# A gate's sums in four column groups of TensorE, its sigmoids and products two tiles at a time, and GpSimd left out

## The chip, the cores and the metric

One core of one Trainium2 chip. The metric is the device time of one execution, in microseconds (us), as the median of the runs shown.

## The reference

Four small graph networks on one set of 256 nodes with 768 features, one after the other. The part that matters is the first, two rounds of relational convolution and gate:

```python
h = relu(_rgcn(x, W_rel1, W_root1, b1, src, dst, edge_type))
h = _gate(h, query_embs, Wg, bg, Wq, bq)
h = relu(_rgcn(h, W_rel2, W_root2, b2, src, dst, edge_type))
h = _gate(h, query_embs, Wg, bg, Wq, bq)

def _gate(h, q, Wg, bg, Wq, bq):            # B = 8, L = 64 queries, N = 32 nodes, F = 768
    h3 = h.reshape(B, N, F)
    hg = einsum('bnf,gf->bng', h3, Wg[:, :F])
    qg = einsum('blf,gf->blg', q, Wg[:, F:]) + bg
    attn = sigmoid(hg[:, :, None, :] + qg[:, None, :, :])
    qi = einsum('bnlf,blf->bnf', attn, q)
    alpha = sigmoid(einsum('bnf,gf->bng', h3, Wq[:, :F]) + einsum('bnf,gf->bng', qi, Wq[:, F:]) + bq)
    return (alpha * tanh(qi) + (1 - alpha) * h3).reshape(B * N, F)
```

A gate has 8 x 32 x 64 sums hg + qg of 768 features: 128 tiles of 128 rows (4 nodes x 32 queries) and 768 columns. Each goes through a sigmoid, is multiplied by its query and summed over the 64 queries of its node. The rest (two graph attentions, a message network with layer norm) is not touched.

## The kernel before

The engines are programmed by hand, each with its own list of instructions in program order, and semaphores between them. Dense products take fp32 weights as two fp32r parts: a piece of weights (768 KB, two blocks of 128 rows) lands in one of three places of `raw`, ScalarE copies it to `whi` (line 688), VectorE takes the rest to `wlo` (line 959), and TensorE makes three products a block (line 1456). SP loads the pieces in order (line 484), each once the split of the piece three before it is done.

The gate works on "turns", one tile each: `k` is a group of four nodes, `a` one half of the queries. `stack` holds, for two batches `s`, the high and low parts of hg and qg; a matmul of it with the pattern `pat` gives hg + qg for 128 pairs of node and query.

- TensorE, `add_turn` (line 1605): two fp32r matmuls of 384 columns into one of three PSUM places (`SLOTS`), three groups of nodes ahead (`LAG`).
- ScalarE (line 805): the sigmoid, in place in PSUM.
- VectorE (line 1111): the product with the queries (`qrep`), PSUM to SBUF (`prod`).
- GpSimd (line 628): the sum of a group's two halves into `psumm`, which lies in `raw`.
- TensorE, `sum_queries` (line 1617): two plain fp32 matmuls of that with a window of `red`, which sum 32 rows for each of four nodes and add them into four of the 128 rows of two PSUM banks.

After 64 groups, and after 32 of them, ScalarE copies 128 nodes' sums to `qi_in` (`take_qi`, line 799). At the end TensorE transposes `qi_in` (12 transposes, line 1506), ScalarE and VectorE copy it out as `thi` and `tlo` (lines 699, 973), the product for alpha follows (72 matmuls of line 1456, job `al`, weights `al2`), VectorE adds (line 1128), ScalarE takes sigmoid and tanh (lines 823, 819). SP's `gate_loads` brings a batch with eight DMAs of 192 KB: two of hg (line 508), two of qg (line 510), four of queries (line 512). `gate_reload` holds SP's next weights until the tanh has read `qi_in`, since that lies in `raw`.

Of the kernel before, what the change touches and what calls it, by code (L numbers as in the profile page):

```python
# [24 lines left out]
F32 = mybir.dt.float32  # L25
# [7 lines left out]
P = 128  # L33
# [10 lines left out]
SLOTS = 3  # L44
LAG = 3
# [82 lines left out]
RED_W = 2 * P - 4  # L128
# [13 lines left out]
def constants():  # L142
# [3 lines left out]
    for j in range(PAIRS):  # L146
        node = (p[:, None] < 64) & (p[:, None] % 32 == 4 * j + col[None] // 32)
        query = (p[:, None] >= 64) & (p[:, None] % 32 == col[None] % 32)
        c[:, C_PAT + j * P:C_PAT + (j + 1) * P] = node | query
    c[:, C_RED:C_RED + RED_W] = np.arange(RED_W)[None] == P - 4 + p[:, None] // 32  # L150
# [19 lines left out]
def build(nc, d):  # L170

    with ExitStack() as ctx:
# [90 lines left out]
        prod = g(3072, 4, 2, D)  # L263
        psumm = raw[:, 0]
        qi_in = raw.rearrange("p s k f -> p (s k) f")[:, 3:3 + NT]
        qir = g(3072, NT, D)
        xt = g(4608, 2, KB, N)
# [77 lines left out]
        add_done = [sem(f"add_done{s}") for s in range(SLOTS)]  # L345
        sig_done = [sem(f"sig_done{s}") for s in range(SLOTS)]
        mul_done = [sem(f"mul_done{s}") for s in range(SLOTS)]
        sum_done = [sem(f"sum_done{s}") for s in range(2)]
        sum_used = [sem(f"sum_used{s}") for s in range(2)]
# [82 lines left out]

        def turn(name):
            return TJOBS.index("T." + name)
# [16 lines left out]
        def turn_of(k, a):  # L451

            n = 2 * k + a
            return n % SLOTS, (4 * PAIRS - n % SLOTS + SLOTS - 1) // SLOTS, n // SLOTS

        def turns_done(eng, sems, i, l, k, a, more):

            s, per, n = turn_of(k, a)
            reached(eng, sems[s], i, per, 4 * per * l + n + more)

        def slot(k, a):
            s = turn_of(k, a)[0]
            return ps[:, 2 * s:2 * s + 2, 0:HALF]


        @block.sync
        def _(sp):
# [26 lines left out]

            def gate_loads(l):

                hg, qg = d["hg_parts"], d["qg_parts"]
                q = d["L0_gnn_query_embs"].rearrange("b (l a) f -> (b l) a f", a=2)

                def load(b, s):  # L500
                    st = stack[:, s].bitcast(F32)
                    for part in range(2):
                        if isinstance(b, int):
                            v = (ghi, glo)[part][b * NB:(b + 1) * NB, 0].bitcast(F32)
                        else:
                            v = hg[part][bass.ds(b * NB, NB), :]
                        v = v.rearrange("n (a f) -> n a f", a=1)
                        sp.dma_start(st[32 * part:32 * part + 32], v.to_broadcast([NB, 2, D])).then_inc(stack_here[s], 16)
                        v = qg[part][bass.ds(b * L, L), :].rearrange("(a l) f -> l a f", a=2)
                        sp.dma_start(st[64 + 32 * part:96 + 32 * part], v).then_inc(stack_here[s], 16)  # L510
                    for k in range(4):
                        sp.dma_start(qrep[32 * k:32 * k + 32, s], q[bass.ds(b * HL, HL)]).then_inc(qrep_here[s], 16)
# [8 lines left out]
                for s in range(2):  # L521
                    load(s, s)
# [3 lines left out]
                with sp.Fori(1, B // 2) as i:  # L526
                    for s in range(2):
# [18 lines left out]
            weights(0, unit("a.al2") + 1)  # L546
            gate_loads(0)
            gate_reload(0)
            weights(unit("b.rel0"), unit("b.al2") + 1)
# [27 lines left out]
        def _(pool):  # L577
# [40 lines left out]
            for l in range(2):  # L618
                store_low_parts(2 + l, d["hg_parts"][1])

                def gate_sums(i):
                    for k in range(2 * PAIRS):
                        s = k % 2
                        turns_done(pool, mul_done, i, l, k, 0, 1)
                        turns_done(pool, mul_done, i, l, k, 1, 1)

# [1260 lines left out]
```

## Time and profile before

| | |
|---|---|
| median of 3 runs | 1248.87 us (1247.39 to 1256.87) |
| the profiled execution | 1246.6 us, of which the span is 1244.8 us |
| granted TensorE clock, mean | 0.965 of full |
| TensorE matmul busy | 1124.5 us (90%) |
| VectorE busy | 814.3 us (65%) |
| ScalarE busy | 562.6 us (45%) |
| GpSimd busy | 424.9 us (34%) |

The profile is of one execution. Busy times are unions of the records of an engine; matmul records overlap, since they are pipelined, so the time that one costs is read from the distance of two starts. The gates fill 221 to 361 us and 481 to 620 us of the span.

### The profile page before, as it was taken

Reading aid. Unit: us, or ns where it says so; the run is one execution under the profiler, and the core shown is the slowest. Engines: PE = TensorE matmul, PEld = TensorE weight load, DVE = VectorE, ACT = ScalarE, POOL = GpSimd, SP = SyncE. Lnnn points to the kernel's source line nnn. Section 1 sums busy time; section 2 is a strip of 40 time slices with the busy share of each in tenths; the row PEclk is TensorE's granted clock in tenths of the full one; section 3 lists DMA queues with packets and bytes.
Section 4 is the critical chain, followed back from the end, with each engine's and each line's share of the span. In section 5 each row is a group of like instructions: output and inputs, shape, how many; then the busy total and the mean of one; then the engine's idle time right before and its main releaser. Section 6 shows DMA issues by size and latency. Waiting matters only on the chain.

```text
span 1244.8 us, 16582 instructions
## 1 busy us (share of the span) xinstructions
PE 1124.5 (90%) x5556; PEld 942.4 (76%) x5556; DVE 814.3 (65%) x1240; ACT 562.6 (45%) x644; POOL 424.9 (34%) x311
## 2 busy tenths in 40 slices
PE   5778999899999998999998889879979997999995
PEld 3458988666769977767697879779959996666785
DVE  7995634899956427999774554554436757888455
ACT  2234324677744326777632324444212334555341
POOL 3420000688940003989700057750010004555000
PEclk9999999899999998999999889899899998999998
DMA  6427444533324527444042226004298657888340
GB/s 206 128 71 274 133 150 160 142 92 84 82 75 148 184 76 202 102 102 102 1 146 83 80 65 178 3 13 155 75 7 164 204 182 221 286 277 277 132 127 26
DMA packets 74050, 162.35 MB, mean 130 GB/s; under 512 B 26018, under 2 KB 31856, under 8 KB 73840
## 3 DMA queue, kind: packets, MB, share of 16 engines
q1 hardware_dynamic: 44704, 121.10, 32.1%
q0 software_dynamic: 8912, 33.96, 9.1%
q10 hardware_dynamic: 20368, 6.39, 4.7%
q8 instruction: 44, 0.72, 0.2%
q14 instruction: 22, 0.18, 0.0%
HBM read 151.85 MB, written 8.18 MB: 129 GB/s over the span
## 4 chain that ended last, share of the span: by engine, by line
PE 76%; DVE 10%; ACT 5%; DMA 3%; issue 3%; POOL 1%; SPq 1%; ACTq 0%; DVEq 0%; POOLq 0%
PE ps L1456 32%; PE ps L1617 12%; PE ps L1787 7%; PE ps L1605 7%; PE ps L1725 4%; PE ps L1516 3%; PE ps L1589 2%; PE ps L1679 2%; PE ps L1777 2%; PE ps L1506 1%; DMA G<-in_L_gnn_query_embs 1%; DMA raw<-in_weights 1%; DVE wlo L959 1%; ACT thi L699 1%; PE ps L1488 1%
## 5 line engine op out<-in xcount | busy, mean ns | idle before, releaser
L959 DVE TENSOR_TENSOR wlo<-raw,whi 128x1536 fp32r<-128x1536 f32 x108 | 189.3, 1758 | 163.8 <-ACT whi L688 162.6
L688 ACT ACTIVATE whi<-raw 128x1536 fp32r<-128x1536 f32 x108 | 160.4, 1487 | 215.8 <-PE ps L1456 187.9
L1111 DVE TENSOR_TENSOR G<-ps,G 128x768 f32<-128x768 f32 x256 | 241.5, 957 | 20.9 <-ACT ps L805 10.9
L628 POOL TENSOR_TENSOR raw<-G 128x768 f32<-128x768 f32 x128 | 233.2, 1823 | 59.3 <-DVE G L1111 30.2
L805 ACT ACTIVATE ps<-ps 128x768 f32<-128x768 f32 x256 | 203.2, 795 | 59.8 <-PE ps L1605 59.5
L1605 PE MATMUL ps<-R 128*128 128x384 f32 x512 | 204.2, 483 | 10.7 <-DVE G L1111 7.9
L1617 PE MATMUL ps<-raw,cst 128*128 128x384 f32 x512 | 208.0, 490 | 2.7 <-ACT raw L799 1.4
L1456 PE MATMUL ps<-whi,thi 128*128 128x384 f32 x672 | 173.7, 339 | 16.6 <-DVE tlo L973 9.4
L1456 PE MATMUL ps<-wlo,thi 128*128 128x384 f32 x672 | 172.2, 337 | 0.0
L1456 PE MATMUL ps<-whi,tlo 128*128 128x384 f32 x672 | 172.1, 337 | 0.0
L1605 PEld LDWEIGHTS ps<-R 128*128 128x128 f32 x512 | 97.6, 194 | 81.5 <-DVE G L1111 11.4
L1456 PEld LDWEIGHTS ps<-whi,thi 128*128 128x128 f32 x672 | 121.6, 190 | 20.7 <-issue 17.3
L1456 PEld LDWEIGHTS ps<-wlo,thi 128*128 128x128 f32 x672 | 122.8, 190 | 0.0
L1456 PEld LDWEIGHTS ps<-whi,tlo 128*128 128x128 f32 x672 | 122.7, 190 | 0.0
L1787 PE MATMUL ps<-G,R 128*128 128x384 f32 (+1 forms) x276 | 100.4, 487 | 0.2 <-ACT G L922 0.2
L1617 PEld LDWEIGHTS ps<-raw,cst 128*128 128x128 f32 x512 | 91.0, 190 | 10.4 <-POOL raw L628 5.3
L922 ACT ACTIVATE G<-G,codes 128x770 f32<-128x770 f32 x69 | 64.6, 937 | 51.9 <-PE ps L1787 47.5
L1456 PE MATMUL ps<-whi,R 128*128 128x384 f32 x384 | 85.0, 342 | 3.0 <-DVE R L1328 2.3
L644 POOL DMA_INDIRECT slots<-codes,G x66 | 79.3, 1201 | 20.1 <-issue 20.1
L1516 PE MATMUL ps<-G 128*128 128x384 bf16 x264 | 56.2, 341 | 22.9 <-DVE G L1022 22.9
L1456 PEld LDWEIGHTS ps<-whi,R 128*128 128x128 f32 x384 | 70.0, 191 | 3.7 <-issue 2.6
L614 POOL DMA_DIRECT2D hg_parts<-R x2 | 1.5, 726 | 205.4 <-DVE R L1064 205.4
(202 smaller groups left out, 1378.2 us busy)
## 6 DMA issues: line engine op xcount, KB each, us to landing
raw<-in_weights SPq DMA_DIRECT2D x108, 768.0 KB, 4.4
G<-in_L_gnn_query_embs SPq DMA_DIRECT2D x64, 192.0 KB, 5.0
R<-qg_parts SPq DMA_DIRECT2D x32, 192.0 KB, 3.8
R<-hg_parts SPq DMA_DIRECT2D x24, 192.0 KB, 2.9
G<-slot_dst SPq DMA_DIRECT2D x23, 192.0 KB, 4.8
G<-in_edge_attr_T SPq DMA_DIRECT2D x22, 147.0 KB
G<-in_query_T SPq DMA_DIRECT2D x2, 768.0 KB, 5.0
qg_parts<-R ACTq DMA_DIRECT2D x2, 768.0 KB, 6.6
```

The costliest lines, as they stand in the source:

```text
L628: pool.tensor_tensor(psumm[:, s], prod[:, k % 4, 0], prod[:, k % 4, 1], ALU.add).then_inc(sum_done[s], 1)
L644: pool.indirect_dma_start(d["slots"], to, slots[:, e], None).then_inc(slots_sent, 16)
L688: act.activation(whi[:, p % PIECES], raw[:, p % PIECES], ACT.Copy).then_inc(w_hi, 1)
L805: act.activation(slot(k, a), slot(k, a), ACT.Sigmoid).then_inc(sig_done[turn_of(k, a)[0]], 1)
L922: act.activation(m32[:, n % 2], gsum[:, n % 2], ACT.Relu, scale=slots[:, n, 2:3]).then_inc(m32_here, 1)
L959: dve.tensor_tensor(wlo[:, p % PIECES], raw[:, p % PIECES], whi[:, p % PIECES], ALU.subtract).then_inc(w_lo, 1)
L1111: dve.tensor_tensor(two(prod[:, k % 4, a]), slot(k, a), two(qrep[:, s, a]), ALU.mult).then_inc(mul_done[turn_of(k, a)[0]], 1)
L1456: ins = pe.matmul(o[h], lhs[:, t * P:(t + 1) * P], w[:, i, kk, h * HALF:(h + 1) * HALF], start=first, stop=last)
L1516: ins = pe.matmul(rows(j, t)[:, h, :], oh[:, k, t * P:(t + 1) * P], oh[:, k, N + h * HALF:N + (h + 1) * HALF], start=start, stop=stop)
L1605: ins = pe.matmul(slot(k, a)[:, h], pat[:, k % PAIRS, :], stack[:, s, a, h * HALF:(h + 1) * HALF], start=True, stop=True)
L1617: ins = pe.matmul(ps[:, 6 + h, 0:HALF], red[:, P - 4 - at:2 * P - 4 - at], psumm[:, k % 2, h * HALF:(h + 1) * HALF], start=at == 0, stop=a ...
L1787: ins = pe.matmul(ps[:, bass.ds((q >> 1) * 2 + (4 * (j % 2) + h), 1), 0:w], hot, m32[:, n % 2, h * HALF:h * HALF + w], start=False, stop=F ...
```

## The change

A "double" `z` is two tiles: the same half of the queries for two groups of four nodes (64 in a gate). TensorE adds both into three PSUM banks, ScalarE takes one sigmoid of 1536 elements to one of six SBUF places (`turned_queries`), VectorE multiplies it there in place, with the queries broadcast over the two tiles. GpSimd has no part. For every two doubles TensorE sums four tiles, each in its own column group of 32: a matmul with 32 columns of `red` writes 32 of the 128 PSUM rows. The rows of the sums are then in another order (`pat` is changed to fit): the transposed copies put it right for the product (`in_node_order`), and eight small DMAs from `qi_in` to `qi_rows` put it right for the tanh. The queries' parts of the first two batches are loaded ahead of the weights of hg (`first_queries`). At the end ScalarE and VectorE each copy one half of the last sums, the first tile is transposed before the last sum, and some matmuls without use (`fill`) stand in TensorE's waits.

The diff, cut to its core:

```diff
-SLOTS = 3
-LAG = 3
+COLS = 4
+DOUBLES = PAIRS
+SUMS = DOUBLES // 2
+TURNED = 6
+LEAD = 4
@@ buffers
-        prod = g(3072, 4, 2, D)
-        psumm = raw[:, 0]
-        qi_in = raw.rearrange("p s k f -> p (s k) f")[:, 3:3 + NT]
+        turned_queries = [g(3072 + 2 * D * n, 2, D) for n in range(4)] + [raw[:, 0], raw[:, 1]]
+        qi_in = raw[:, 2]
+        qi_rows = g(4608, NT, D)
+        def double(z):
+            return ps[:, 4 - 3 * (z % 2):7 - 3 * (z % 2), :].rearrange("p b c -> p (b c)")
+        gate_sums = [ps[:, 0, 0:HALF], ps[:, 7, 0:HALF]]
+        def what(z):
+            b, n = z // DOUBLES, z % DOUBLES
+            return b, n // 4, n // 2 % 2, n % 2
@@ SP
+            def first_queries(l):
+                ready(sp, "qg1")
+                sp.wait_ge(hi_stored, 16 * 2)
+                sp.wait_ge(lo_stored, 16 * 2)
+                if l:
+                    sp.wait_ge(add_done, B * DOUBLES * l)
+                for b in range(2):
+                    for part in range(2):
+                        load_queries(b, part)
-                with sp.Fori(1, B // 2) as i:
-                    for s in range(2):
-                        turns_done(sp, add_done, i - 1, l, PAIRS * s + PAIRS - 1, 1, 1)
-                        turns_done(sp, mul_done, i - 1, l, PAIRS * s + PAIRS - 1, 1, 1)
-                        load(i * 2 + s, s)
+                for b in range(2, B):
+                    read = DOUBLES * (B * l + b - 1)
+                    sp.wait_ge(add_done, read)
+                    sp.wait_ge(mul_done, read)
+                    load(b)
             def gate_reload(l):
+                for t in range(NT):
+                    sp.wait_ge(red_took, 2 * NT * l + 2 * t + 2)
+                    if t == 0:
+                        sp.wait_ge(sum_done, B * SUMS * (l + 1))
+                    for c in range(COLS):
+                        sp.dma_start(qi_rows[c:P:COLS, t], qi_in[c * P // COLS:(c + 1) * P // COLS, t]).then_inc(qi_here, 16)
                 ready(sp, "T." + "ab"[l] + ".qi")
-                sp.wait_ge(al_here, 3 * l + 1)
+                sp.wait_ge(qi_here, 16 * NT * COLS * (l + 1))
-            weights(0, unit("a.al2") + 1)
+            weights(0, unit("a.hg"))
+            first_queries(0)
+            weights(unit("a.hg"), unit("a.al2") + 1)
@@ GpSimd
-                        pool.tensor_tensor(psumm[:, s], prod[:, k % 4, 0], prod[:, k % 4, 1], ALU.add).then_inc(sum_done[s], 1)
@@ ScalarE
+                    act.wait_ge(sum_done, B * SUMS * l + B * SUMS // NT * (t + 1))
+                    for h in range(NT - t):
+                        act.activation(two(qi_in[:, t])[:, h], gate_sums[h], ACT.Copy).then_inc(red_took, 1)
-                            act.activation(slot(k, a), slot(k, a), ACT.Sigmoid).then_inc(sig_done[turn_of(k, a)[0]], 1)
+                for z in range(B * DOUBLES):
+                    act.wait_ge(add_done, B * DOUBLES * l + z + 1)
+                    if z == TURNED - 2:
+                        act.wait_ge(w_lo, PIECES * (unit(L_ + ".al2") + 1))
+                    if z >= TURNED:
+                        act.wait_ge(sum_done, B * SUMS * l + (z - TURNED) // 2 + 1)
+                    act.activation(turned_queries[z % TURNED].rearrange("p e f -> p (e f)"), double(z), ACT.Sigmoid).then_inc(sig_done, 1)
+                    if z == B * DOUBLES // NT + LEAD:
+                        take_qi(0)
                 take_qi(1)
-                act.activation(qir, qi_in, ACT.Tanh).then_inc(al_here, 1)
+                act.wait_ge(qi_here, 16 * NT * COLS * (l + 1))
+                act.activation(qir, qi_rows, ACT.Tanh).then_inc(al_here, 1)
@@ VectorE
-                            dve.tensor_tensor(two(prod[:, k % 4, a]), slot(k, a), two(qrep[:, s, a]),
-                                              ALU.mult).then_inc(mul_done[turn_of(k, a)[0]], 1)
+                for z in range(B * DOUBLES):
+                    b, _, a, _ = what(z)
+                    if z % DOUBLES == 0:
+                        dve.wait_ge(qrep_here[b % 2], 64 * (B // 2 * l + b // 2 + 1))
+                    dve.wait_ge(sig_done, B * DOUBLES * l + z + 1)
+                    t = turned_queries[z % TURNED]
+                    dve.tensor_tensor(t, t, qrep[:, b % 2, a:a + 1, :].to_broadcast([P, 2, D]), ALU.mult).then_inc(mul_done, 1)
+                dve.wait_ge(sum_done, B * SUMS * (l + 1))
+                dve.tensor_copy(two(qi_in[:, 1])[:, 1], gate_sums[1]).then_inc(red_took, 1)
@@ TensorE
+                def add_turn(z):
+                    b, half, a, e = what(z)
+                    if z % DOUBLES == 0:
+                        pe.wait_ge(stack_here[b % 2], 64 * (B // 2 * l + b // 2 + 1))
+                    if z >= 2:
+                        pe.wait_ge(sig_done, B * DOUBLES * l + z - 1)
+                    o = double(z)
+                    for u in range(2):
+                        for f, to in ((0, 512), (512, D)) if u == 0 else ((0, 256), (256, D)):
+                            ins = pe.matmul(o[:, u * D + f:u * D + to], pat[:, COLS * half + 2 * e + u, :],
+                                            stack[:, b % 2, a, f:to], start=True, stop=True)
+                    ins.then_inc(add_done, 1)
+                def sum_queries(n):
+                    b, half, a, _ = what(2 * n)
+                    at = P // COLS // 4 * (b % 4) + 4 * half
+                    first, last = n % (B * SUMS // NT) == 0, n % (B * SUMS // NT) == B * SUMS // NT - 1
+                    pe.wait_ge(mul_done, B * DOUBLES * l + 2 * n + 2)
+                    if first and n:
+                        pe.wait_ge(red_took, 2 * NT * l + 2)
+                    for h in range(2):
+                        for c in range(COLS):
+                            ins = pe.matmul(gate_sums[h][c * P // COLS:(c + 1) * P // COLS],
+                                            red[:, P // COLS - 4 - at:2 * P // COLS - 4 - at],
+                                            turned_queries[(2 * n + c // 2) % TURNED][:, c % 2, h * HALF:(h + 1) * HALF], start=first, stop=last)
+                    ins.then_inc(sum_done, 1)
+                def fill(times):
+                    for _ in range(times):
+                        pe.matmul(double(1)[:, 0:HALF], sel[:, 0, :], bias[:, 0:HALF], start=True, stop=True)
+                add_turn(0)
+                wait_taken(pe, L_ + ".al1")
+                for z in range(1, LEAD):
+                    add_turn(z)
+                for n in range(B * SUMS):
+                    for z in (2 * n + LEAD, 2 * n + LEAD + 1):
+                        if z < B * DOUBLES:
+                            add_turn(z)
+                    if n == B * SUMS - 1:
+                        pe.wait_ge(sig_done, B * DOUBLES * (l + 1))
+                        turn_tile(L_ + ".qi", 0)
+                        fill(4)
+                    sum_queries(n)
+                fill(5)
+                turn_tile(L_ + ".qi", 1)
                 product(unit(L_ + ".al2"), L_ + ".al", turned(L_ + ".qi"), True, True)
```

## Rows read from the trace of the kernel before

**Rows 1.** The page: the span, and the chain that ended last, by engine.
```profile
span 1244.8 us, 16582 instructions
PE 76%; DVE 10%; ACT 5%; DMA 3%; issue 3%; POOL 1%; SPq 1%; ACTq 0%; DVEq 0%; POOLq 0%
```

**Rows 2.** The chain in the first gate: start us, us, what.
```profile
231.74 0.65 PE ps L1617 x2
232.39 0.35 PE ps L1605 x2
```

**Rows 3.** The timeline of the first gate's steady part: start us, us, instructions.
```profile
284.24 5.94 DVE L1111 TENSOR_TENSOR G<-ps,G 128x768 f32<-128x768 f32 x6
```

**Rows 4.** Groups by line and shape of VectorE, ScalarE, GpSimd: count, busy us, mean ns.
```profile
L1111 DVE TENSOR_TENSOR G<-ps,G 128x768 f32<-128x768 f32 x256 | 241.5, 957 | 20.9 <-ACT ps L805 10.9 <-DMA G<-in_L_gnn_query_embs 0.8
L959 DVE TENSOR_TENSOR wlo<-raw,whi 128x1536 fp32r<-128x1536 f32 x108 | 189.3, 1758 | 163.8 <-ACT whi L688 162.6 <-DVE R L1064 0.3 <-DVE tlo L971 0.2
...
L805 ACT ACTIVATE ps<-ps 128x768 f32<-128x768 f32 x256 | 203.2, 795 | 59.8 <-PE ps L1605 59.5
...
L885 ACT ACTIVATE G<-ps 128x1536 f32<-128x1536 f32 x5 | 7.3, 1451 | 8.1 <-PE ps L1715 7.7 <-ACT G L863 0.4
...
L628 POOL TENSOR_TENSOR raw<-G 128x768 f32<-128x768 f32 x128 | 233.2, 1823 | 59.3 <-DVE G L1111 30.2 <-PE ps L1617 24.9 <-issue 0.2
```

**Rows 5.** Stretches: length, PE, PEld, DVE, ACT, POOL busy us (count), PEclk, DMA share, GB/s.
```profile
221.00:230.00 9.00, 5.17 (x15) 3.64 (x16) 6.77 (x8) 5.97 (x9) 2.87 (x2) 0.71 0.96 228
...
270.00:290.00 20.00, 19.67 (x80) 14.17 (x79) 18.97 (x21) 15.46 (x21) 18.34 (x11) 1.00 0.30 80
```

**Rows 6.** Groups by line and shape of TensorE, matmuls and weight loads.
```profile
L1617 PE MATMUL ps<-raw,cst 128*128 128x384 f32 x512 | 208.0, 490 | 2.7 <-ACT raw L799 1.4 <-POOL raw L628 1.1
L1605 PE MATMUL ps<-R 128*128 128x384 f32 x512 | 204.2, 483 | 10.7 <-DVE G L1111 7.9 <-DMA R<-qg_parts 1.5 <-DVE tmp L983 1.1
...
L1605 PEld LDWEIGHTS ps<-R 128*128 128x128 f32 x512 | 97.6, 194 | 81.5 <-DVE G L1111 11.4 <-issue 6.7 <-ACT tmp L707 3.1
```

**Rows 7.** The timeline of the first gate's start.
```profile
216.09 1.90 SPq L512 DMA_DIRECT2D G<-in_L_gnn_query_embs  x4
...
220.91 1.48 ACT L688 ACTIVATE whi<-raw 128x1536 fp32r<-128x1536 f32 x1
...
222.42 1.76 DVE L959 TENSOR_TENSOR wlo<-raw,whi 128x1536 fp32r<-128x1536 f32 x1 [1.26 <-ACT whi L688]
224.95 2.69 DVE L1111 TENSOR_TENSOR G<-ps,G 128x768 f32<-128x768 f32 x3 [0.77 <-DMA G<-in_L_gnn_query_embs]
```

**Rows 8.** The timeline of the first gate's end.
```profile
349.91 5.94 DVE L1111 TENSOR_TENSOR G<-ps,G 128x768 f32<-128x768 f32 x6
...
358.38 1.56 PE L1617 MATMUL ps<-raw,cst 128*128 128x384 f32 x4 [0.21 <-POOL raw L628]
...
361.07 1.29 PEld L1506 LDWEIGHTS ps<-cst,raw 128*128 128x128 f32 x12 [1.75 <-issue]
361.11 1.50 PE L1506 MATMUL ps<-cst,raw 128*128 128x128 f32 x12 [1.16 <-ACT raw L799]
...
363.74 0.59 PE L1456 MATMUL ps<-whi,thi 128*128 128x384 f32 x2 [1.13 <-DVE tlo L973]
```

**Rows 9.** DMA issues of the first gate: KB each, median us to landing.
```profile
G<-in_L_gnn_query_embs SPq DMA_DIRECT2D x32, 192.0 KB, 4.9
```

**Rows 10.** The chain after the first gate: start us, us, what.
```profile
366.53 6.87 DMA raw<-in_weights
...
376.63 0.96 DVE tmp L1128
```

**Rows 11.** The timeline of the second gate: its first product, and the first matmul behind it.
```profile
484.22 2.69 DVE L1111 TENSOR_TENSOR G<-ps,G 128x768 f32<-128x768 f32 x3
...
622.70 0.59 PE L1456 MATMUL ps<-whi,thi 128*128 128x384 f32 x2 [1.13 <-DVE tlo L973]
```

More of the change, by code:

```diff
@@ L127 @@
 C_RED = C_ID + P
-RED_W = 2 * P - 4
+RED_W = 2 * P // COLS - 4
 C_IOTA = C_RED + RED_W
@@ L344, in build @@
         qrep_here = [sem(f"qrep_here{s}") for s in range(2)]
[L345 to L349, printed above, removed]
+        add_done = sem("add_done")
+        sig_done = sem("sig_done")
+        mul_done = sem("mul_done")
+        sum_done = sem("sum_done")
+        qi_here = sem("qi_here")
         red_took = sem("red_took")
@@ L619, in _ @@
                 store_low_parts(2 + l, d["hg_parts"][1])
[L621 to L625, printed above, removed]
-                        reached(pool, sum_used[s], i, 8, 32 * l + k // 2)
-                        pool.tensor_tensor(psumm[:, s], prod[:, k % 4, 0], prod[:, k % 4, 1], ALU.add).then_inc(sum_done[s], 1)
-                gate_sums(0)
-                with pool.Fori(1, B // 2) as i:
-                    gate_sums(i)
             for n, name in enumerate(att_names):
@@ L1594, in _ @@
                 plain(L_ + ".al1", L_ + ".h", "bq")
-                wait_taken(pe, L_ + ".al1")
-                def add_turn(i, k, a):
-                    s = k // PAIRS
-                    if k % PAIRS + a == 0:
-                        pe.wait_ge(stack_here[s], i * 64 + (256 * l + 64))
-                    turns_done(pe, mul_done, i, l, k, a, 0)
-                    for h in range(2):
-                        ins = pe.matmul(slot(k, a)[:, h], pat[:, k % PAIRS, :], stack[:, s, a, h * HALF:(h + 1) * HALF], start=True, stop=True)
-                    ins.then_inc(add_done[turn_of(k, a)[0]], 1)
@@ L1622, in gate_steps @@
-                def gate_steps(i, last):
-                    for k in range(2 * PAIRS):
-                        for a in range(2):
-                            if k + LAG < 2 * PAIRS:
-                                add_turn(i, k + LAG, a)
-                            elif not last:
-                                add_turn(i + 1, k + LAG - 2 * PAIRS, a)
-                            sum_queries(i, k, a)
-                for k in range(LAG):
-                    for a in range(2):
-                        add_turn(0, k, a)
@@ L1634, in _ @@
-                for i in range(B // 2):
-                    gate_steps(i, i == B // 2 - 1)
-                for s in range(SLOTS):
-                    pe.wait_ge(mul_done[s], 4 * (l + 1) * turn_of(s // 2, s % 2)[1])
-                pe.wait_ge(red_took, NT * (l + 1))
-                turn_rows(L_ + ".qi")
+                wait_taken(pe, L_ + ".hg")
+                def add_turn(z):
[10 more added lines that the diff above has]
+                    ins.then_inc(add_done, 1)
```

116 lines of the change are left out of this document (42 added, 74 removed).

## Prediction

> **What bounds the kernel now.** I read the chain that ended last first: TensorE holds 76% of the span [rows 1]. The change touches only the two gates, so the next view is the chain inside the first gate. There the steady part is one repeated pair: two halves of a sum (0.65 us) and two halves of an addition (0.35 us) [rows 2]. That is 1.00 us for one turn of 768 elements, and TensorE waits for nobody. Where the reader should look next is how close the others are. VectorE makes six products in 5.94 us, 0.99 us each, of which 0.957 us is the instruction and 0.033 us the gap [rows 3, 4]. GpSimd adds two turns in 1.823 us of 2.0 us. ScalarE needs 0.795 us of 1.0 [rows 4]. So TensorE and VectorE are bounds within some per cent of each other, at a full granted clock [rows 5]: what helps TensorE alone gains nothing here, and what is gained is decided by the slower of the two afterwards.
>
> The two kinds of TensorE work differ. Line 1605 has one record for each matmul of the source (512 for 2 gates x 128 turns x 2 halves). Line 1617 has 512 records where the source has 256 matmuls (2 gates x 64 pairs x 2 halves) [rows 6]: a matmul of plain fp32 is two passes, one after the other, 0.65 / 2 = 0.325 us each for 384 columns, while an fp32r one of 384 columns is one pass of 0.175 us [rows 2].
>
> **The change part by part.** I count by "double" (two turns, 1536 elements a partition; 64 in a gate, 128 in the kernel). Before, a double costs 1.99 us.
>
> VectorE: two products of 0.957 us become one of 1536 elements with both inputs in SBUF. The nearest row is the weight split of the same size and places, 1.758 us [rows 4]; with the gap of 0.033 us a double takes 1.79 us. I take it as it stands; the bounds are 1.79 and 1.98 (as slow as two).
>
> ScalarE: two sigmoids of 0.795 us become one of 1536 elements, PSUM to SBUF. The copy of the same shape and places took 1.451 us [rows 4]. With two PSUM places, one place needs 1.45 for its sigmoid, 0.70 for its addition and some 0.2 us for each handover, 2.55 us, so the two places give a double every 1.3 us. ScalarE stays below VectorE. Its fifth sigmoid also waits for the last weight split, since it writes into the weights' raw buffer; that split ends at 224.18 us, before the fifth is due. Halfway it makes two extra copies (under 0.6 us each); it runs four doubles ahead, so they are covered, and TensorE's seventeenth sum, which waits for them, is covered by six SBUF places.
>
> GpSimd: its 128 additions go. They ended no long wait in the steady part, so by themselves they are worth nothing there; at the gate's end they are on the path.
>
> TensorE, additions: still 1536 columns of fp32r for a double, cut 512 + 256: 0.70 us by [rows 2]. Same cost.
>
> TensorE, sums: this is the unknown. For two doubles there were 4 fp32 matmuls = 8 passes = 2.6 us. Now there are 8 matmuls (2 halves x 4 column groups) = 16 passes, each with only 32 weight columns and its own moving data. No row of this trace has matmuls on different column groups. Let S be the time of those 16 passes. If the four groups run fully beside each other, S = 4 x 0.325 = 1.3 us; if they don't at all, S = 16 x 0.325 = 5.2 us. TensorE then needs 2 x 0.70 + S for two doubles, VectorE 2 x 1.79 = 3.58. So VectorE sets the pace as long as S is under 2.18 us, an overlap factor of 2.4 out of 4; with S = 2.6 us (a factor of 2) the pace is as it was. I take S under 2.18 us: each group has its own weights, its own output partitions and its own input, which is what the change needs to be able to overlap at all, and anything from 2.4 to 4 gives the same time. The issue of instructions isn't a limit: 48 loads and matmuls for two doubles, and the transposes show a load and a matmul every 0.108 us [rows 8], so 24 x 0.108 = 2.6 of 3.58 us.
>
> The Trainium skill ("TensorE: Matmul & The Clock Gate", Part 3, the table of measured speedups) gives 2.38 for three column groups of 32 columns; at that factor S would be 5.2 / 2.38 = 2.2 us, an estimate from that page, just at the point where VectorE still sets the pace. Nothing in this trace shows it, and the page does not speak of fp32's double passes.
>
> The gate's start: the first product waits until 224.95 us for query data issued from 216.09 us [rows 7]. The change puts four of sixteen loads (first query parts) ahead of the weights of hg, so SP issues 1.3 us less in front of them. But VectorE still has the last weight split until 222.42 + 1.76 = 224.18 us, and the first sigmoid ends at 220.91 + 1.48 + 1.45 = 223.8 us. First product: 224.2 instead of 224.95 us, 0.75 us gained. The moved loads stand in the weight stream, 4 x 192 KB, as much as one piece of weights; weights are loaded three pieces ahead, so I cost them at nothing (at most 3 us per gate if that lead isn't there).
>
> The middle: 64 x 1.79 = 114.6 us, so the last product ends at 338.8 us; before at 349.91 + 5.94 = 355.85 us [rows 8]. The reload of the stack for the next batch is released by the last product of the batch before the last, and its first addition is wanted four doubles (7.2 us) later. Four issues of some 0.5 us and a landing of up to 4.9 us [rows 9] make 6.9 us, and after that VectorE has another 4.7 us before it runs dry: hidden, with less spare than the rest.
>
> The end: before, from the last product to the first matmul of the al product 363.74 - 355.85 = 7.9 us pass, with GpSimd's last two additions in them. After: last sum 1.7 us (the middle of 1.3 and 2.2), copies by ScalarE and VectorE at once 0.7, handovers 0.4, then the transposes and the first copies, 363.74 - 361.11 = 2.63 us, less the six transposes of the first tile made earlier, 6 x 0.108 = 0.65 [rows 8]. Sum 4.8 us, the al product starts at 343.6 us: 20.1 us earlier. What is late next is the reload of weights. Before, the second piece lands at 373.40 us, and its two splits end just when the sum of al is taken at 376.63 us [rows 10]. After, the copies end at 341.3; SP issues four reordering copies (0.6 us each, 2.5 us), they land some 2.6 us later, then two pieces of weights need 7.6 us and their splits 3.3 us: 357.4 us. That is 19.2 us before 376.63. The second gate repeats the first (484.22 to 622.70 us, 138.5 us, against 138.8) [rows 11]. Together 2 x 19.2 = 38.4 us off the profiled execution's 1246.6 us: 1208 us. The median of the runs shown is 2.3 us above that execution, so 1210 us.
>
> **The rivals.** *Same-group passes serialise (about no change).* The two passes of one fp32 matmul use the same column group, one after the other, and TensorE starts its matmuls in the order of the program. Then the second pass of one matmul can overlap only with the first pass of the next: 16 passes take 9 steps, S = 2.9 us, factor 1.8. TensorE sets the pace. From the second product (227.8 us) on there are 58 additions left at 0.70 and 32 sums at 2.9: 133.4 us, to 361.2; with 3.1 us of end, 364.3 against 363.74 before. Where TensorE changes between 128 and 32 columns, a weight load (0.19 us [rows 6]) may stand uncovered, 64 times: up to 12 us a gate. So 1249 to 1275 us. For it speaks that the two passes do follow each other in [rows 2]. The same page of the Trainium skill, Part 3, says that matmuls are strictly in order in start and end, which is the rule that speaks against this change; this trace agrees in that no matmul overtakes another.
>
> *The column groups don't overlap (slower).* Each 32-column matmul costs as much as one of 128 columns, and twice as many are made. S = 5.2 us: 227.8 + 58 x 0.70 + 32 x 5.2 = 434.8, + 3.1 = 437.9 against 363.74 us, 74 us a gate, 1395 us. It decides as soon as the overlap factor is under 1.8. For it: no row of this trace has one matmul streaming beside another. Against it: the groups share nothing but the array.
>
> *Between.* S from 2.2 to 2.6 us (factor 2 to 2.4): 3.6 to 4.0 us for two doubles, 1212 to 1236 us.
>
> The granted clock could fall while TensorE waits for VectorE; in the start of the gate, with TensorE idle for 3 us at a stretch, it was 0.71, and in the steady part 1.00 [rows 5]. With S under 2.18 TensorE works 2.7 to 3.5 of 3.58 us and is never idle for longer than 0.9 us, so I put this inside the rivals.
>
> **How the numbers follow.** VectorE's pace 0.52; between 0.08; serial passes 0.25, half of it within 1% and half slower; no overlap 0.15. The prediction is the likeliest case, 1210 us; its own range is 1203 (the end costs nothing more than the smallest rows) to 1216 (moved loads not hidden). The range of 8 in 10 takes in the between case and the serial one: 1203 to 1275 us; 1395 us stays outside. One per cent, 12.5 us, is about what a measurement of this kernel can tell from no change: faster 0.60, same 0.14, slower 0.26.
>
> **What would show it.** Right: VectorE's product once every 1.79 us at 1758 ns, with next to no idle time, the chain in the gates through VectorE, sixteen passes of line 1617's successor started in under 2.2 us, first product to al product 119 us. Wrong: the chain still through TensorE's sums; passes that start 0.325 us apart throughout (no overlap), or in steps where the second pass of one group starts with the first of the next (serial). A landing of the stack or of the reordered rows that ends VectorE's idle time would make me wrong in the size only.

## The result, and the profile after

The changed kernel takes 1199.37 us in the median of 5 runs (1195.43 to 1207.15), the kernel before 1253.67 us with the runs made beside it. The ratio is 0.957, 95% interval 0.953 to 0.9615. The profiled execution is the slowest of the five, 1207.15 us with a span of 1205.2 us. So the change is faster, more than forecast, and the time lies 4 us below the forecast's range (1203 to 1275 us).

Cut both spans at the same four events: VectorE's first product of a gate and its addition for alpha (line 1128 before, 1139 after). The stretches of before, then of after (length, busy us of each engine with counts, PEclk, DMA share, GB/s):

```profile
0.00:224.95 224.95, 189.24 (x1020) 153.81 (x1020) 151.45 (x335) 77.24 (x87) 34.63 (x37) 0.99 0.51 163
224.95:376.63 151.68, 145.84 (x592) 106.23 (x593) 127.77 (x135) 106.85 (x133) 116.61 (x64) 0.98 0.33 89
376.63:484.22 107.59, 100.43 (x540) 92.18 (x538) 49.43 (x39) 40.16 (x37) 0.72 (x1) 1.00 0.51 160
484.22:635.80 151.58, 145.84 (x594) 106.54 (x595) 129.66 (x136) 107.04 (x134) 116.63 (x64) 0.98 0.35 90
635.80:1244.80 609.00, 543.13 (x2814) 483.59 (x2812) 355.95 (x599) 231.33 (x254) 156.30 (x145) 0.94 0.50 133
```
```profile
0.00:223.91 223.91, 190.15 (x1023) 154.38 (x1024) 151.33 (x336) 76.97 (x86) 34.16 (x37) 0.99 0.51 165
223.91:350.66 126.75, 117.50 (x870) 69.99 (x869) 114.52 (x72) 94.84 (x72) 0.00 (x0) 0.99 0.40 107
350.66:461.14 110.48, 102.68 (x529) 93.92 (x528) 49.40 (x40) 39.98 (x36) 0.72 (x1) 0.95 0.52 164
461.14:586.99 125.85, 115.53 (x865) 68.19 (x864) 116.28 (x73) 94.72 (x72) 0.00 (x0) 1.00 0.41 108
586.99:1205.20 618.21, 550.26 (x2806) 489.40 (x2804) 356.37 (x599) 231.27 (x254) 155.39 (x145) 0.92 0.46 132
```

The gates give 24.9 and 25.7 us. The stretch between them is 2.9 us longer and the untouched rest 9.2 us, both at a lower granted clock than before (0.95 against 1.00, and 0.92 against 0.94). In the gate the bound has changed from TensorE to VectorE. The chain of after, 205 to 360 us, by line (line 1125 is VectorE's product):

```profile
by line: DVE G L1125 44.1%; DVE raw L1125 20.5%; PE ps L1467 10.3%; issue 6.8%; DMA raw<-in_weights 3.7%; DMA G<-raw 2.4%; SPq L562 2.3%; ACT whi L708 1.9%; DVE tmp L1145 1.2%; DVE G L1143 1.2%; PE ps L1636 1.0%; DVE wlo L976 0.9%; DVE tmp 
```

The steady part on the timeline (answering [rows 2, 3]; line 1636 makes the sums, line 1622 the additions), and two lines further on:

```profile
282.20 0.19 PEld L1636 LDWEIGHTS ps<-G,cst 128*32 128x32 f32 x8 [1.99 <-issue]
282.24 1.50 PE L1636 MATMUL ps<-G,cst 128*32 128x384 f32 x16 [1.70 <-ACT raw L820]
282.56 0.15 PEld L1636 LDWEIGHTS ps<-G,cst 128*32 128x32 f32 x4 [0.17 <-issue]
282.88 0.16 PEld L1636 LDWEIGHTS ps<-G,cst 128*32 128x32 f32 x4 [0.17 <-issue]
283.66 1.67 PE L1622 MATMUL ps<-R 128*128 128x512 f32 x8
...
285.26 1.50 PE L1636 MATMUL ps<-raw,cst 128*32 128x384 f32 x16
...
303.98 6.78 DVE L1125 TENSOR_TENSOR G<-G 128x1536 f32<-128x1536 f32 x4
310.66 1.78 DVE L1125 TENSOR_TENSOR raw<-raw,G 128x1536 f32<-128x1536 f32 x1
```

The sixteen passes of the sums take 1.50 us, with weight loads in fours 0.32 us apart: four column groups stream at once, and S is the 1.3 us of full overlap (4 x 0.325) and 0.2 us more. From the sums' start to the additions' start pass 1.42 us (282.24 to 283.66), from there to the next sums 1.60 (285.26): TensorE needs 3.02 us for two doubles, where the forecast's sum had 2.7, and VectorE needs 3.34, so TensorE is only a tenth behind the bound. VectorE starts four products at 303.98 and the next at 310.66: 1.670 us each, though one is recorded with 1.767 us:

```profile
L1125 DVE TENSOR_TENSOR G<-G x88: 1752/1768/1783, 223.9 to 566.2; 128x1536 f32<-128x1536 f32 x88
```

From its first product's start to its last product's end a gate takes 106.9 us (223.91 to 330.79) against 130.9 before.

### The profile page after: what moved, and what is told of

It reads as the page before. It is cut to its first block, busy times and chain, and to the rows that moved or that the text cites. A ratio compares the mean times of both kernels' runs of the same rounds, so it can differ in the third digit from the quotient of the medians.

```text
span 1205.2 us, 16535 instructions
## 1 busy us (share of the span) xinstructions
PE 1076.1 (89%) x6086; PEld 875.9 (73%) x6086; DVE 787.9 (65%) x1114; ACT 537.8 (45%) x518; POOL 190.3 (16%) x183
## 4 chain that ended last, share of the span: by engine, by line
PE 61%; DVE 27%; ACT 4%; issue 3%; DMA 3%; SPq 1%; POOL 0%; ACTq 0%; DVEq 0%
PE ps L1467 34%; DVE G L1125 11%; PE ps L1806 7%; DVE raw L1125 5%; PE ps L1744 4%; PE ps L1531 3%; PE ps L1698 3%; PE ps L1604 3%; PE ps L1796 2%; PE ps L1521 1%; PE ps L1685 1%; DVE wlo L976 1%; DMA raw<-in_weights 1%; PE ps L1720 1%; DVE G L1038 1%
## 5 line engine op out<-in xcount | busy, mean ns | idle before, releaser
L1125 DVE TENSOR_TENSOR G<-G 128x1536 f32<-128x1536 f32 x88 | 149.0, 1767 | 0.0
L828 ACT ACTIVATE G<-ps 128x1536 f32<-128x1536 f32 x88 | 123.2, 1452 | 19.9 <-PE ps L1622 19.9
L1622 PEld LDWEIGHTS ps<-R 128*128 128x128 f32 x512 | 78.7, 190 | 55.0 <-issue 30.8
L1622 PE MATMUL ps<-R 128*128 128x512 f32 (+1 forms) x512 | 110.5, 357 | 5.4 <-ACT G L828 4.5
L664 POOL DMA_INDIRECT slots<-codes,G x66 | 78.5, 1189 | 20.1 <-issue 20.1
L1636 PE MATMUL ps<-G,cst 128*32 128x384 f32 x704 | 65.9, 492 | 12.6 <-DVE G L1125 9.1
L1125 DVE TENSOR_TENSOR raw<-raw,G 128x1536 f32<-128x1536 f32 x40 | 68.7, 1767 | 0.0
L1806 PEld LDWEIGHTS ps<-G,R 128*128 128x128 f32 x276 | 51.7, 191 | 20.1 <-issue 1.9
L828 ACT ACTIVATE raw<-ps 128x1536 f32<-128x1536 f32 x40 | 56.0, 1453 | 7.9 <-PE ps L1622 7.9
```

The lines of the kernel that those rows point to most:

```text
L664: pool.indirect_dma_start(d["slots"], to, slots[:, e], None).then_inc(slots_sent, 16)
L828: act.activation(turned_queries[z % TURNED].rearrange("p e f -> p (e f)"), double(z), ACT.Sigmoid).then_inc(sig_done, 1)
L1125: dve.tensor_tensor(t, t, qrep[:, b % 2, a:a + 1, :].to_broadcast([P, 2, D]), ALU.mult).then_inc(mul_done, 1)
L1622: ins = pe.matmul(o[:, u * D + f:u * D + to], pat[:, COLS * half + 2 * e + u, :], stack[:, b % 2, a, f:to], start=True, stop=True)
L1636: ins = pe.matmul(gate_sums[h][c * P // COLS:(c + 1) * P // COLS], red[:, P // COLS - 4 - at:2 * P // COLS - 4 - at], turned_queries[(2 * ...
L1806: ins = pe.matmul(ps[:, bass.ds((q >> 1) * 2 + (4 * (j % 2) + h), 1), 0:w], hot, m32[:, n % 2, h * HALF:h * HALF + w], start=False, stop=F ...
```

## The experiments

The table gives, for each profile, the first gate's and the second's time from first to last product, from there to the addition for alpha, the stretch between the gates, and the rest; the ratio with its interval where several runs were timed (each against the kernel before on the same chip). Apart from the first row, one without a ratio rests on a single execution.

| kernel | products | end | between | rest | span | ratio |
|---|---|---|---|---|---|---|
| before | 130.9, 130.6 | 20.8, 21.0 | 107.6 | 609.0 | 1244.8 | |
| changed | 106.9, 106.9 | 19.9, 19.0 | 110.5 | 618.2 | 1205.2 | 0.957 (0.953 to 0.9615) |
| changed again | 106.9, 106.9 | 19.9, 19.3 | 109.8 | 610.0 | 1195.6 | 0.956 (0.952 to 0.961) |
| changed, third | 106.9, 106.9 | 19.6, 19.2 | 107.7 | 617.2 | 1201.7 | 0.961 (0.957 to 0.965) |
| one group | 210.1, 210.7 | 31.4, 31.3 | 109.4 | 619.2 | 1436.2 | |
| two groups | 135.5, 135.5 | 22.2, 22.6 | 109.8 | 622.8 | 1271.6 | |
| by group | 106.9, 106.9 | 20.1, 19.9 | 109.8 | 606.0 | 1193.3 | |
| one-tile products | 111.3, 111.3 | 19.9, 19.4 | 109.0 | 625.5 | 1221.3 | 0.972 (0.968 to 0.977) |
| products from PSUM | 139.1, 139.5 | 20.1, 21.0 | 109.5 | 612.5 | 1265.6 | |
| before, fewer sums | 119.5, 119.6 | 20.4, 23.8 | 108.2 | 621.0 | 1237.7 | |
| GpSimd's share | 119.8, 125.9 | 20.7, 19.2 | 107.7 | 617.7 | 1235.5 | 0.984 (0.978 to 0.991) |
| no fill | 106.9, 106.9 | 20.0, 19.7 | 110.1 | 619.6 | 1206.9 | 0.959 (0.955 to 0.963) |
| old loads | 106.9, 106.9 | 20.0, 19.6 | 111.2 | 622.7 | 1212.1 | 0.958 (0.953 to 0.962) |
| longer fill | 106.9, 106.9 | 18.7, 19.0 | 107.4 | 615.0 | 1197.9 | 0.955 (0.951 to 0.960) |
| two queues | 106.9, 106.9 | 17.9, 17.5 | 107.4 | 619.9 | 1200.0 | 0.952 (0.948 to 0.956) |
| two queues, again | 106.9, 106.9 | 17.9, 18.5 | 107.4 | 622.1 | 1204.1 | 0.958 (0.954 to 0.962) |
| weights first | 106.9, 106.9 | 18.3, 20.8 | 108.9 | 618.0 | 1203.1 | 0.959 (0.953 to 0.964) |
| both reloads | 106.9, 106.9 | 17.5, 20.6 | 107.6 | 620.3 | 1203.6 | 0.960 (0.955 to 0.965) |

**What the column groups are worth.** Sums in one group:

```diff
-gate_sums[h][c * P // COLS:(c + 1) * P // COLS], ... start=first, stop=last
+gate_sums[h][0:P // COLS], ... start=first and c == 0, stop=last and c == COLS - 1
```


> All sums go to the first column group of 32; same number and shape of matmuls, and the four tiles' sums land in one another's rows. Theory that the groups stream beside each other: without that the 16 passes take 5.2 us instead of 1.5, TensorE sets the pace at 6.6 us for two doubles, and from first to last product of a gate about 205 us pass instead of 107: some 1395 us. Rival, that the 32-column form is cheap by itself (few weights to load, few rows to write): the passes still start closer than 0.325 us and the time stays under 1250 us.

Measured 1438.2 us, 210 us from first to last product. In two groups (`c % 2` in place of `c`, the first two with start, the last two with stop):

> The four tiles' sums go to two column groups. Theory of free overlap of groups: 16 passes in 8 steps of 0.325, 2.6 us; TensorE needs 1.4 + 2.6 = 4.0 us for two doubles, 128 us from first to last product, about 1242 us. Theory that the two passes of one matmul hold up the next group's start (order in pairs): 12 steps or more, 3.9 us, 170 us a gate, 1325 us.

Measured 1273.6 us, 135.5 us. The sums of two doubles with the additions around them, first with one group, then with two (the loads are shown in part):

```profile
282.15 1.67 PE L1622 MATMUL ps<-R 128*128 128x512 f32 x8
283.75 5.35 PE L1636 MATMUL ps<-raw,cst 128*32 128x384 f32 x16
284.10 0.11 PEld L1636 LDWEIGHTS ps<-raw,cst 128*32 128x32 f32 x1 [0.21 <-issue]
284.42 0.11 PEld L1636 LDWEIGHTS ps<-raw,cst 128*32 128x32 f32 x1 [0.21 <-issue]
...
289.02 1.67 PE L1622 MATMUL ps<-R 128*128 128x512 f32 x8
```
```profile
282.10 1.67 PE L1622 MATMUL ps<-R 128*128 128x512 f32 x8
283.69 2.77 PE L1636 MATMUL ps<-G,cst 128*32 128x384 f32 x16
284.04 0.12 PEld L1636 LDWEIGHTS ps<-G,cst 128*32 128x32 f32 x2 [0.21 <-issue]
284.37 0.12 PEld L1636 LDWEIGHTS ps<-G,cst 128*32 128x32 f32 x2 [0.21 <-issue]
...
286.40 1.67 PE L1622 MATMUL ps<-R 128*128 128x512 f32 x8
```

The step is 0.32 us in all three; it starts one pass with one group, two with two, four with four. A 32-column pass is not cheaper than a 128-column one (0.325 us [rows 2]). TensorE's work for two doubles, from one start of the additions to the next, takes 6.87 us with one group (282.15 to 289.02) and 4.30 with two (282.10 to 286.40). The passes alone would make 1.40 + 5.2 and 1.40 + 2.6, so some 0.3 us are over each time: 0.2 between the additions and the sums, 0.1 on the way back. Before the change TensorE alternated between the same two kinds of work at one width, and a turn took its four passes' 1.00 us [rows 2]. So about 0.15 us for each change between 128 and 32 columns is the likely reading, an estimate; no run isolates it.

**Whether the order of passes matters.**

```diff
-for h in range(2):
-    for c in range(COLS):
+for c in range(COLS):
+    for h in range(2):
```


> Same matmuls, but the two halves of a tile follow each other, so neighbours in the program use the same column group. Theory that TensorE starts matmuls in the order of the program: only neighbours of different groups overlap; four passes of a group in a row, 13 steps of 0.325, S = 4.2 us, TensorE sets the pace at 5.6 us for two doubles, 180 us a gate, 1345 us. Rival, that passes are taken out of order where their group is free: S stays 1.5 us and the time at 1200 us.

```profile
282.16 0.86 PEld L1636 LDWEIGHTS ps<-G,cst 128*32 128x32 f32 x16 [1.99 <-issue]
282.19 1.52 PE L1636 MATMUL ps<-G,cst 128*32 128x384 f32 x16 [1.70 <-ACT raw L820]
```

The sixteen passes took 1.52 us, and the one execution 1195.5 us: the rival held. In strict order they would have taken 4.2 us. So where neighbours in the program wait for the same group, matmuls for other groups must start ahead of them; that is worked out from the time, the grouped rows don't show the order itself. The strict order that the forecast's rival of serial passes rested on does not hold between column groups here.

**What a product costs.** Two instructions of 768 in place of one of 1536, still in SBUF:

```diff
-dve.tensor_tensor(t, t, qrep[...].to_broadcast([P, 2, D]), ALU.mult).then_inc(mul_done, 1)
+for e in range(2):
+    ins = dve.tensor_tensor(t[:, e], t[:, e], qrep[:, b % 2, a], ALU.mult)
+ins.then_inc(mul_done, 1)
```


> VectorE multiplies one tile of 768 at a time, SBUF to SBUF; all else as changed. In the profile of the changed kernel a product is recorded with 1.767 us but they start 1.67 us apart. Theory that a record's last 0.1 us overlaps the next instruction, which the forecast missed: two products of 0.957 start 0.86 apart, 1.72 us a double, 110 us from first to last, 3 us a gate slower (+0.5%). Theory of the forecast (a gap of 0.033 us behind each): 1.98 us a double, 127 us, 20 us a gate, +3.3%.

```profile
299.70 5.29 DVE L1126 TENSOR_TENSOR G<-G 128x768 f32<-128x768 f32 x6
304.91 3.55 DVE L1126 TENSOR_TENSOR raw<-raw,G 128x768 f32<-128x768 f32 x4
308.39 4.42 DVE L1126 TENSOR_TENSOR G<-G 128x768 f32<-128x768 f32 x5
```

Ten starts in 8.69 us, 0.869 each for a record of 0.950: 111.3 us from first to last product, as the first theory had it (110), not 127. The whole kernel was slower by more than that theory's 0.5%: the ratio is 0.972 against 0.957. Of this the gates' products are 8.8 us (0.7%); most of what is left stands in the untouched rest (625.5 us, at a granted clock of 0.92), and why is open. By two sizes, 0.869 and 1.670 us, a fixed part of 0.07 us and 1.04 ns an element.

**Sigmoids left in PSUM.** ScalarE writes `double(z)` in place, VectorE reads it there and writes the SBUF place, TensorE's next addition waits for the product instead of the sigmoid:

```diff
-act.activation(turned_queries[z % TURNED]..., double(z), ACT.Sigmoid)
+act.activation(double(z), double(z), ACT.Sigmoid)
-dve.tensor_tensor(t, t, qrep[...], ALU.mult)
+dve.tensor_tensor(t, double(z)..., qrep[...], ALU.mult)
-    pe.wait_ge(sig_done, B * DOUBLES * l + z - 1)
+    pe.wait_ge(mul_done, B * DOUBLES * l + z - 1)
```


> The sigmoid stays in place in PSUM, as before the change, still two tiles at once; VectorE reads it there and writes the product to the six SBUF places. A PSUM place is then held through the product too. Theory that the two PSUM places bind: addition 0.7, sigmoid 1.45, product 1.77 and three handovers of 0.1 to 0.2, 4.3 us for a place, 2.15 us a double, 137 us from first to last product, 60 us slower in all (1255 us). Rival, that only VectorE's own read matters (957 ns for 768 elements from either): pace stays 1.67 to 1.7, 1200 us.

Measured 1267.7 us in one execution. VectorE makes two products in 4.29 us (281.37 to 285.66), 2.15 us a double, as the first theory had it. It works in pairs and then waits:

```profile
281.37 3.42 DVE L1125 TENSOR_TENSOR G<-ps,G 128x1536 f32<-128x1536 f32 x2 [0.87 <-ACT ps L824]
...
285.66 3.42 DVE L1125 TENSOR_TENSOR raw<-ps,G 128x1536 f32<-128x1536 f32 x2 [0.87 <-ACT ps L824]
```

So without the sigmoid's output in SBUF nothing is left of the gain: 139.1 us from first to last product is more than the 130.9 before the change. It is what lets two PSUM places of three banks do.

**Freeing TensorE alone.** In the kernel before, the second half of the features is left out of the sums, but for the first and last of each half gate:

```diff
+if h == 1 and at not in (0, P - 4):
+    return
```


> The kernel before with the second half of the features left out of the sums (all but the first and last of each half gate): TensorE's work for a turn falls from 1.0 to about 0.68 us. It asks what freeing TensorE alone would have given, GpSimd kept. Theory: GpSimd is next, 1.823 us and a handover of 0.1 us for two turns: 0.93 to 0.96 us a turn, 119 to 123 us from first to last product (130.9 before), 16 to 22 us faster in all. Rival (VectorE 0.99 us a turn as read from the trace of before): no change, 129 to 131 us.

Measured 119.5 us and 1239.5 us, one execution: two turns take 1.87 us, 0.04 more than GpSimd's 1.823 us for them, and GpSimd is busy for 19.0 of the 20 us from 270 us on. So GpSimd is next, as the theory had it. With GpSimd kept, sums at half their price give about 11 us a gate of the 24, and cheaper ones could give little more.

**GpSimd given a share.** Products with `z % 8 == 3` move to GpSimd (same instruction, a semaphore of its own; TensorE and SP wait for both):

> One product in eight is made by GpSimd, the rest by VectorE; otherwise the changed kernel. GpSimd took 1.823 us for 768 elements, so some 3.6 us for 1536, in 13.4 us. Theory that the two engines work beside each other: VectorE has 7 x 1.67 = 11.7 us for eight doubles, ScalarE 8 x 1.45 + gaps, so 1.5 us a double, 9 to 12 us a gate faster, 1180 us. Rival, that with both inputs in SBUF VectorE is held while GpSimd works (the Trainium skill, SBUF - State Buffer, says so of two SBUF inputs): 11.7 + 3.6 = 15.3 us for eight, 122 us a gate, 1230 us.

```profile
286.51 4.56 POOL L673 TENSOR_TENSOR raw<-raw,G 128x1536 f32<-128x1536 f32 x1 [8.71 <-ACT raw L850]
287.69 5.00 DVE L1149 TENSOR_TENSOR raw<-raw,G 128x1536 f32<-128x1536 f32 x1
...
549.67 12.87 POOL L673 TENSOR_TENSOR G<-G 128x1536 f32<-128x1536 f32 x1 [10.38 <-ACT G L850]
568.57 5.10 DVE L1149 TENSOR_TENSOR G<-G 128x1536 f32<-128x1536 f32 x3 [9.31 <-ACT G L850]
```

The rival held: 1233.1 us, 119.8 us in the first gate. VectorE's product that came behind GpSimd's took 5.00 us instead of 1.77. It ended at 292.69 us, 1.6 us after GpSimd's (291.07), so it advanced only once GpSimd was through. The Trainium skill says so (SBUF — State Buffer, "Summary: rules for kernel authors"): when VectorE has two inputs in SBUF and GpSimd's instruction reads SBUF, the second one to issue fully blocks until the first finishes. This trace agrees. The second gate took 125.9 us since one of GpSimd's products is recorded with 12.87 us and VectorE then stood idle for 9.31; why that one took so long is open. Before the change VectorE read one input from PSUM, and its products took 957 ns with GpSimd's additions beside them [rows 4]. So it is likely that moving the product to SBUF and dropping GpSimd belong together, though no run has the product in SBUF and GpSimd's additions.

**The small parts.** Without `fill`:

> The nine matmuls without use at each gate's end are left out. Theory that they keep the granted clock up: TensorE then idles about 2 us and 1 us around the last sum, and the clock falls for some of the al product: up to 6 us a gate slower, if the level is lost for 10 us; the product's matmuls would then start 0.35 us apart. Rival: gaps that short lose nothing, no change.

Ratio 0.959, the gates as long as with it: the gain, if any, is under what was measured. Queries loaded late, as before the change:

> The queries' parts of the first two batches are loaded with the gate's other loads, as before the change. Theory: VectorE's first product, now right behind its last weight split, waits for data again as before: 0.5 to 2 us a gate, 1 to 4 us in all. Rival: the split hides it, no change.

The first product comes at 224.91 us instead of 223.91 (222.85 and 224.26 in the other two profiles of the changed kernel), and the ratio is the same: some 1 us a gate at best, not told from nothing.

**Where the rest went.** The changed kernel again, twice:

> The changed kernel as it is, timed again. The two gates took 51.5 us less in the first pair of profiles, the rest 12.1 us more, at a lower granted clock outside the gates. If that rest is chance, the ratio is again 0.957 or below, and in this profile the rest (from the second sum of alpha to the end, plus the stretch between the gates) is back near 609 + 108 us. If the change costs it something lasting, the rest stays near 618 + 110 us. In both cases VectorE's products start 1.67 us apart.

> The changed kernel a third time, beside the next one on the same chip. Expected ratio 0.953 to 0.960.

Ratios 0.956 and 0.961. The untouched rest was 618.2, 610.0 and 617.2 us in three profiles of one program, at a granted clock of 0.92, 0.94 and 0.93: most of the 9.2 us is chance of the execution. Between the gates it was 110.5, 109.8 and 107.7, at 0.95, 0.97 and 0.98. Chance has a part there too, but in that stretch the change also has one. The same 30 us in the changed kernel (granted clock 0.83; 0.89 and 0.94 in its other two profiles), in two queues and in longer fill:

```profile
350.00:380.00 30.00, 26.23 (x130) 25.15 (x130) 16.24 (x16) 11.40 (x11) 0.00 (x0) 0.83 0.41 135
```
```profile
350.00:380.00 30.00, 27.08 (x159) 26.31 (x158) 16.84 (x15) 12.19 (x12) 0.00 (x0) 1.00 0.48 160
```
```profile
350.00:380.00 30.00, 28.74 (x169) 28.26 (x168) 16.83 (x16) 12.90 (x12) 0.00 (x0) 1.00 0.49 161
```

Longer fill is one number:

```diff
-WAITS = {"T.b": 22, ...
+WAITS = {"T.b": 37, ...
```


> The changed kernel with 37 instead of 22 matmuls without use before the next transposes behind the first gate. In both profiles of the changed kernel the stretch from the second gate's side of that point is 2 to 3 us longer than before the change (110 against 107.6 us from the sum of alpha to the second gate's first product), and the granted clock is at its lower level for 7 to 10 us in it. Theory that TensorE's longer idle time there (2.8 us, 0.5 before the change) loses the clock: with the gap filled the stretch is back at 107.4 us, 2.5 us faster in all (0.2%). Rival, that late weights make it longer: stays at 110 us.

The profile has the expected 107.4 us and a full clock; but one of the changed kernel's own had 107.7, and the ratio 0.955 is too near to the others to show 2.5 us. In the changed kernel TensorE stands idle before the transposes of "T.b", since alpha's addition comes 3 us after the al product:

```profile
347.76 3.98 PE L1499 MATMUL ps<-bias,sel 128*128 128x384 f32 x22
350.66 1.81 DVE L1139 TENSOR_TENSOR tmp<-ps,tmp 128x768 f32<-128x768 f32 x2
...
354.53 1.54 PE L1521 MATMUL ps<-cst,tmp 128*128 128x128 f32 x6 [2.80 <-DVE tmp L1145]
```

TensorE is idle for 2.80 us, and six transposes take 1.54 us where six took 0.87 before. The addition is late since the weights are. SP issues the eight reordering DMAs from 332.45 to 337.48 us and the next weights only from 341.01 us on, when those have landed. With four of them from GpSimd's queue (a second semaphore, four `pool.dma_start`):

> Four of the eight DMAs that reorder the sums' rows are issued by GpSimd instead of SP, so SP's next weights wait for half the issues (5.0 us now). Theory that the weights' path sets the gate's end: sum of alpha up to 2.5 us earlier in each gate, 3 to 5 us in all, 0.3% faster. Rival: the landing of a GpSimd DMA is as late as SP's eighth, or the al product (ends 347.7 us, the sum is at 350.7) is next at once: 0 to 2 us.

> The kernel with half of the reordering DMAs issued by GpSimd, again. Profiles gave its gates 3.7 us less and the stretch between them 2.4 us less than the changed kernel. If that is real, its ratio is again 0.004 to 0.005 below the changed kernel's on the same chip; if the first pair of ratios (0.9519 against 0.9564, with overlapping intervals) was chance, the two agree within 0.002.

Both profiles have shorter ends (17.5 to 18.5 us) and 107.4 us between: 4.5 and 5.5 us less than the mean of the changed kernel's three profiles. The ratios were 0.0045 and 0.003 below the changed kernel's on the same chip, both times with overlapping intervals, so that it beats the changed kernel is likely and not shown. Next, SP loads two of three pieces ahead of the reordering, alone and with both queues:

> SP loads the first two pieces of the next weights as soon as the last sum is done, ahead of the eight reordering DMAs, since only the third piece has to wait for them. Theory that the weights' path ends the gate: the sum of alpha then follows the al product, 2 to 3 us earlier in each gate, and the clock holds behind the first: 5 to 8 us in all (ratio to the kernel before 0.952). Rival: the reordered rows land behind 1.5 MB of weights, tanh and VectorE's subtraction come 4 us later and delay the splits by as much: no change.

> Weights first, and four of the eight reordering DMAs issued by GpSimd. Theory: the reordered rows come 2 us earlier than in the other, so neither path is late, 6 to 9 us less than the changed kernel (ratio 0.950). Rival: no more than one of the two alone (0.952), since the al product is next after either.

The first gate's end is shorter (18.3, 17.5), the second's longer (20.8, 20.6): there VectorE's subtraction, its sum into `x` and the splits stand in one line behind the later tanh. The ratios, 0.959 and 0.960, show no gain. For the first that is the rival; for both together neither theory held, since the rival too had expected 0.952.

## Why the prediction was wrong

**The pace of VectorE is the step that failed.** The forecast says "with the gap of 0.033 us a double takes 1.79 us"; measured it is 1.670. The gap had been read from [rows 3], but there VectorE waited for TensorE's pace: six products in 5.94 us, the last of them 0.957, start 1.00 us apart, which is TensorE's time for a turn and no cost of VectorE. And a recorded 1.758 us is no lower bound for the distance of two starts. The run with one-tile products shows it by itself. Rows of before had it too. At the gate's start, where TensorE was ahead, [rows 7] have three products in 2.69 us: with 0.957 for the last they start 0.87 us apart, and so do the three of [rows 11]. Two splits in a row, of the size of a double, are recorded near 700 us:

```profile
689.38 1.76 DVE L959 TENSOR_TENSOR wlo<-raw,whi 128x1536 fp32r<-128x1536 f32 x1 [0.76 <-ACT whi L688]
697.05 3.42 DVE L959 TENSOR_TENSOR wlo<-raw,whi 128x1536 fp32r<-128x1536 f32 x2
```

One alone is 1.76 us, two are 3.42, so they start 1.66 us apart. At the measured pace 64 doubles take 106.9, not 114.6 us: 15.4 us in the two gates that the forecast left out. Since 1.79 was also taken as the lower bound, the range ended at 1203 us.

**That the profiled execution agreed is chance.** Forecast for it were 1208 us, and it took 1207. Set against the forecast, its products took 15.4 us less, its two ends 1.7 us more, the stretch between 3.6 us more and the rest 9.2 us more. The rest is a matter of the granted clock in that execution. The stretch between is so in part; the forecast did not look at what the shorter gate does behind itself. The span of before was also a low one (1246.6 us against a median that became 1253.67 with more runs).

**The sums: right.** The sixteen passes took 1.50 us, so S is inside "under 2.18", and the groups' overlap is the condition for the whole gain: the no-overlap rival was computed as 1395 us and is 1438 us when made. What that sum lacked is 0.3 us of TensorE's time for two doubles (6.87 for 6.6), so that the first gate's last sum ends at 447.2 us and not at 434.8; 12 of the 43 us between the two times are the rest and the stretch between the gates. For S = 2.6 the rival "between" had 1236 us, and the run with two groups 1274: in each gate the products took 7.5 us more than 32 x 4.0 and the end 4 us more than 18.6, and the rest and the stretch between took 16 us more, at a granted clock of 0.955 over the whole execution.

**The serial-pass rival** (0.25) was excluded by the changed kernel itself: it had nine steps and S = 2.9 us, and 1.50 us were measured. The run with the other order of passes adds that no strict order is kept between groups.

**Start and end.** The first product came at 223.91 us (224.2 forecast), behind the weight split as described. The al product started 4.4 us after the last product (4.8 forecast). Alpha's sum came 19.9 and 19.0 us after the last product (18.6 forecast): SP's eight issues took 5.0 us, where the forecast had counted only the last four, since the kernel holds all eight until the last sum. TensorE's idle time behind the first gate, and the clock that it cost, were named nowhere.

**ScalarE, the reload of the stack:** VectorE waited for neither, and a sigmoid took 1.45 us as forecast.

## What to carry to other kernels

The cost of an instruction on an engine that becomes the bound is the distance of two starts where nothing else held it, not its recorded duration plus a gap read where another engine set the pace; look for two of the same kind in a row anywhere in the trace. Sums that use few output rows are worth spreading over column groups, and it pays off up to where the next engine binds: here the sigmoid's output in SBUF was as necessary as the groups. When a stage gets shorter, look at what its filler matmuls were tuned to cover behind it.

## What the runs showed of the hardware

- Column groups of 32 stream at once, both passes of plain fp32 included: 16 passes of 384 columns in 1.50 us with four groups, 2.77 with two, 5.35 with one. The order of the matmuls in the program didn't matter between groups (1.50 against 1.52 us).
- TensorE's alternation between 128 and 32 columns took 0.3 us more for two changes than the passes by themselves (4.30 for 4.0 us, 6.87 for 6.6).
- VectorE's consecutive products start 0.08 to 0.1 us before the record of the one ahead ends (0.869 for 0.950, 1.670 for 1.767 us), from SBUF and, with 3.42 us for two of 1.76, from PSUM.
- GpSimd and VectorE, each with two inputs in SBUF: GpSimd took 4.0 to 5.0 us for 1536 elements (once 12.87), and VectorE's product behind it up to 5.0 us instead of 1.77.
- One program's executions differed by up to 1% (1195.4 to 1207.2 us) with the mean granted clock (0.965 and 0.953 in those two).
